# Narrower node spans, late gathered pairs and one closing norm in a two-layer graph network

## The chip, the cores and the metric

One core of one Trainium2 chip runs the kernel. The metric is the device time of one execution in microseconds (us). Beside it one execution was profiled; all rows below are of that one, with times counted from the start of its span.

## The reference

The graph has 3125 nodes with 16 features each and 103,125 edges, sorted by their target node (`dst`); every edge has a source, 16 attributes and one of 90 types. Two layers follow each other, each added to its input and normalized:

```python
# layer 0: two rounds of "sum the sources of each target, then two small matrices"
agg = segment_sum(x[src], dst)            # (3125, 16)
h   = relu((agg + (1+eps)*x) @ wa + ba) @ wb + bb
x   = layernorm(x + log_softmax(second_round(relu(h))))
# layer 1: one matrix per edge type, weighted by a scalar logit per edge
e   = [x[src] @ Ws.T, edge_attr @ Ws.T, x[dst] @ Ws.T] @ Wa.T
msg = (x[src] @ W_rel[edge_type]) * e
x   = layernorm(x + segment_sum(msg, dst))
```

## The kernel before

Edges are cut into 806 tiles of 128 in their sorted order, so that a tile touches only a few neighbouring target nodes. A test of the inputs at the start (the differences `slack`, compared with the constants `bound`) sets a flag: only if every tile keeps within the spans given to it does the fast path run, otherwise a general path that gathers from a table per edge.

**Window stage (about 34 to 245 us).** 203 groups of four tiles each build a count matrix of sources against targets. In 29 chunks of seven groups VectorE writes one-hot rows by comparing keys with a ruler: `window_keys` (L1062) once for each of the four tiles of a group, `window_lows` (L1068) and the keys of the previous tile (L1077). TensorE multiplies them (L1544, L1547) and ScalarE copies each group's result into the count matrix (L739). A tile's key row covers a span of nodes (`SPANS`: 8, 10, 12 and 12 of them) times 25 blocks of sources, hence 200, 250, 300 and 300 columns. Each chunk is written in two halves (four and three groups), and a half is overwritten only when TensorE has read the one before. Dense products follow as soon as count columns are complete.

**Between (245 to 306 us).** Edge attributes are multiplied down to a logit, softmax and layer norm make x2, the tables for layer 1 are written.

**Chunk stage (306 to 855 us).** Layer 1 runs in 31 chunks of 13 pairs of tiles. Of each chunk seven pairs take their source rows by matrix products on TensorE (`gather_window`, L1710, 24 matmuls a pair), and the other six by twelve indirect DMAs that GpSimd issues (`gather_window_rows`, L638) into one of two buffers `x_rows`. For every chunk SyncE broadcasts the target logits with 13 small DMAs from `b_tab` (`spread_dst_logits`, L532) and one larger row `rem_tab` (`spread_digits`, L520). VectorE's `messages(n, k)` then does, in this order: type one-hots (L1370), for each of seven windows a masking (`mask`, L1391) and a sum (`pick_x`, L1396), between them the gathered pairs ("dma": scale L1400 at window 0, factor L1406, weight L1413, two outer products L1419 at windows 2 and 3), the source one-hots of the next chunk (L1361 at windows 1, 4, 4 and 5), and at the end the same four steps for the seven TensorE pairs ("pe"). TensorE sums the outer products by type (`fill`, L1730, seven fills a chunk, fp32) and then by target (`sum_chunk`, L1740). ScalarE copies the fills (L845) and adds the sums at their places (L862, L863), which it loads as register values first (`sum_places`, L850).

The order is kept by semaphores. `s_outer` counts finished halves of a chunk's outer products, two a chunk: GpSimd starts chunk n's gathers at 2n-3 (chunk n-2 has read its buffer), SyncE starts chunk n's logits at 2n-2 (all of chunk n-2), and SyncE's queue is in order, so the `rem_tab` row of chunk n+1 stands behind the 13 logits of chunk n. TensorE runs per chunk: four gather windows of this chunk and three of the next, each followed by a fill of the chunk before, the sum of the chunk before that after the first window. `mask` of a window frees the PSUM bank of a later gather window.

**End (855 to 888 us).** `fold_nodes` (L1775) turns the sums into node rows, in two parts: blocks 0 to 19 (`EARLY`) as soon as their sums stand, blocks 20 to 24 after the last chunk; each is added to x2 and normalized by `layer_norm` (L1196 to L1204) with a square root on ScalarE (L868, L905) and written by its own DMA (L582, L584 and L585).

A pair's two tiles have spans of 8 and 10 nodes out of 12 (`PAIR_SPANS`), so that the two forms of a fill matmul have 128 and 160 columns, the outer products 7 or 6 times as many.

TensorE's order at the end is: windows of chunk 30 with the fills of 29, fold of blocks 0 to 19, sum of chunk 29 with the fills of 30, sum of chunk 30, fold of blocks 20 to 24.

Of the kernel before, what the change touches and what calls it, by code (L numbers as in the profile page):

```python
# [6 lines left out]
BF16 = mybir.dt.bfloat16  # L7
FP16 = mybir.dt.float16
I32 = mybir.dt.int32
ALU = mybir.AluOpType  # L10
# [3 lines left out]
P = 128  # L14
# [26 lines left out]
G = 2  # L41
W = 12
WINDOWS = TILES // G
# [13 lines left out]
DSTS = NODES + W - 1  # L57
# [14 lines left out]
SPANS = ((0, 8), (2, 12), (5, 17), (8, 20))  # L72
HALVES = ((0, 4), (4, 7))
HALF_KEYS = CA * sum(b - a for a, b in SPANS) * NC
# [8 lines left out]
EARLY_CHUNKS = -(-GA * (AFTER[4] + 1) // (CW * G))  # L83
assert EARLY_CHUNKS < WCHUNKS - 1
# [29 lines left out]
def build_gnn(nc, x, src, dst, attr, etype, eps1, w1a, b1a, w1b, b1b, eps2, w2a, b2a, w2b, b2b,  # L114
# [14 lines left out]
    with ctx:  # L129
# [52 lines left out]
        window = sb("window", [P, n_lo + n_key + n_prev], BF16)  # L182
        win_lo = window[:, 0:n_lo].rearrange("p (t k) -> p t k", k=P)
        win_key, at = [], n_lo
        for a, b in SPANS:
            n = CA * (b - a) * NC
            win_key.append(window[:, at:at + n].rearrange("p (j k) -> p j k", j=CA))
            at += n
        win_prev = window[:, at:].rearrange("p (k j c) -> p k j c", k=2, j=CA)
# [5 lines left out]
        def pane(n):  # L195

            at, cells[0] = cells[0], cells[0] + 2 * n
            assert cells[0] <= n_lo + n_key + n_prev, cells[0]
# [6 lines left out]
        assert cells[0] <= n_lo + n_key + n_prev  # L205
# [36 lines left out]
        slack = carve([P, 8 * EDGE_BLOCKS]).rearrange("p (k b) -> p k b", k=8)  # L242
        bound = carve([P, 8 * EDGE_BLOCKS]).rearrange("p (k b) -> p k b", k=8)
# [58 lines left out]
        by_type = carve([RELS, 2 * F * CW * W]).rearrange("r (k i w d) -> r k i w d", k=2, i=F, w=CW)  # L302
# [144 lines left out]

        def sorted_flag(eng):
# [4 lines left out]
        def _(sp):  # L453
# [128 lines left out]
            sp.dma_start(out[0:EARLY * P, :].rearrange("(c p) f -> p c f", p=P), tA[:, 0:EARLY, :]).then_inc(s_out, 16)  # L582
            sp.wait_ge(s_res, 2)
            sp.dma_start(out[EARLY * P:top, :].rearrange("(c p) f -> p c f", p=P), tA[:, EARLY:NC - 1, :]).then_inc(s_out, 16)  # L584
            sp.dma_start(out[top:NODES, :], tA[0:NODES - top, NC - 1, :]).then_inc(s_out, 16)  # L585
            sp.wait_ge(s_out, 48)
# [3 lines left out]
        def _(pool):  # L590
# [64 lines left out]
        def _(act):  # L655
# [183 lines left out]
            def copy_fill(n, k, i):  # L839

                a, b = FILLS[i]
# [3 lines left out]
                act.copy(by_type[:, k, :, a:b, :], PS[FILL_BANK[i]][0:RELS, 0:(b - a) * W * F].rearrange(  # L845
# [10 lines left out]
            def copy_sum(n, j, at):  # L856

                o = PS[OUT_BANK][:, j * W:(j + 1) * W]
# [4 lines left out]
                nc.scalar.copy(sums[:, bass.ds(at + 1, W - 1)], o[:, 1:W]).then_inc(s_c3, 1)  # L863

            def root_of_early():

# [1014 lines left out]
```

## Time and profile before

| | us |
|---|---|
| median of 3 runs (lowest, highest) | 892.34 (891.32, 893.25) |
| the profiled execution | 889.62 |
| its span in the trace | 887.6 |
| TensorE busy (matmuls) | 737.9, 83% |
| VectorE busy | 736.6, 83% |
| ScalarE busy | 440.7, 50% |
| GpSimd busy | 399.4, 45% |

TensorE and VectorE have the same share of busy time, but not in the same places: VectorE is full in the first third of the span, TensorE from 345 us to 855 us. The shares must therefore be read by stage.

### The profile page before, as it was taken

What the parts mean: (1) busy time and instruction counts of PE and PEld (TensorE: products, weight loads), DVE (VectorE), ACT (ScalarE), POOL (GpSimd) and SP (SyncE); (2) the same over time, 40 slices, a digit from 0 to 9 for tenths busy, and PEclk for the clock granted to TensorE, in tenths of its full rate; (3) what the DMA queues carried; (4) which work ended last, traced back from release to release, by engine and by line L of the source; (5) the groups of instructions that cost most, each with busy time, mean ns of one, the idle gap of its engine ahead of it and who ended that gap; (6) DMA issues with size and microseconds to landing.
All of it is one profiled execution on the core that took longest, in us unless ns stands there. A gap on an engine that the chain in (4) does not pass through costs nothing.

```text
span 887.6 us, 27639 instructions
## 1 busy us (share of the span) xinstructions
PE 737.9 (83%) x9597; PEld 644.7 (73%) x9597; DVE 736.6 (83%) x1416; ACT 440.7 (50%) x1491; POOL 399.4 (45%) x380
## 2 busy tenths in 40 slices
PE   2366677677688328999999999999999999999993
PEld 2244444444433227999999999999999999999992
DVE  3899989999869819888898898899889889989941
ACT  2265666766623302355555555555555555555533
POOL 1300000000000377777767777776777777677200
PEclk9999999999989569999999999999999999999986
DMA  4000000000036120211111121121121111111100
GB/s 96 15 1 1 1 2 1 1 1 1 2 134 206 22 35 9 57 33 32 36 47 31 33 52 31 31 54 30 31 54 30 31 36 49 31 33 43 16 3 11
DMA packets 92037, 30.23 MB, mean 34 GB/s; under 512 B 77484, under 2 KB 86277, under 8 KB 91984
## 3 DMA queue, kind: packets, MB, share of 16 engines
q1 hardware_dynamic: 77800, 25.79, 11.2%
q0 software_dynamic: 11904, 3.26, 3.3%
q10 hardware_dynamic: 2280, 0.52, 0.3%
q8 instruction: 28, 0.46, 0.2%
q14 instruction: 25, 0.20, 0.1%
HBM read 28.76 MB, written 0.75 MB: 33 GB/s over the span
## 4 chain that ended last, share of the span: by engine, by line
PE 66%; DVE 21%; issue 5%; DMA 3%; ACT 2%; POOL 1%; ACTq 1%; DVEq 0%; SPq 0%; POOLq 0%
PE ps L1710 31%; PE ps L1730 23%; DVE window L1062 9%; PE ps L1740 4%; DVE window L1068 4%; PE ps L1544 4%; PE ps L1573 2%; DVE window L1098 2%; DVE window L1101 2%; POOL arena L638 1%; DMA arena<-x_tab,src_row 1%; PE ps L1775 1%; DVE window L1077 0%; DMA arena<-in_L_gnn_b2b 0%; DMA window<-in_edge_attr 0%
## 5 line engine op out<-in xcount | busy, mean ns | idle before, releaser
L638 POOL DMA_INDIRECT arena<-x_tab,src_row x372 | 389.3, 1047 | 407.5 <-DMA x_tab<-arena 270.7
L1710 PE MATMUL ps<-arena 128*128 128x119 bf16 x5208 | 322.8, 218 | 28.6 <-DVE arena L1391 20.0
L1710 PEld LDWEIGHTS ps<-arena 128*128 128x128 bf16 x5208 | 306.3, 99 | 37.4 <-DVE arena L1391 20.5
L1730 PE MATMUL ps<-arena 128*90 128x128 f32 (+1 forms) x1612 | 239.3, 291 | 0.0
L845 ACT COPY arena<-ps 90x384 f32<-90x384 f32 (+1 forms) x217 | 98.0, 451 | 223.0 <-PE ps L1730 215.9
L1730 PEld LDWEIGHTS ps<-arena 128*90 128x90 f32 x1612 | 191.6, 159 | 7.6 <-issue 7.6
L1544 PE MATMUL ps<-window 128*128 128x300 bf16 (+2 forms) x812 | 116.3, 287 | 61.0 <-DVE window L1068 60.7
L739 ACT CAST arena<-ps 128x500 f32 x203 | 121.4, 598 | 77.6 <-PE ps L1547 58.4
L1419 DVE TENSOR_TENSOR arena<-arena,ps 128x768 f32<-128x768 f32 (+1 forms) x124 | 136.6, 1122 | 1.1
L1062 DVE TENSOR_TENSOR window<-iota_hi,doubled 128x800 bf16<-128x800 f16 (+1 forms) x232 | 131.6, 627 | 0.3 <-PE ps L1547 0.3
L1544 PEld LDWEIGHTS ps<-window 128*128 128x128 bf16 x812 | 64.7, 100 | 92.0 <-DVE window L1068 71.5
L1391 DVE TENSOR_TENSOR arena<-ps,arena 128x238 f32<-128x238 f32 x217 | 87.2, 402 | 48.0 <-PE ps L1710 44.1
L862 ACT ACTIVATE arena<-ps,arena 128x1 f32 x403 | 105.0, 261 | 28.3 <-issue 3.9
L1396 DVE TENSOR_REDUCE arena<-arena 128x34 f32<-128x238 f32 x217 | 86.9, 400 | 6.4
L1361 DVE TENSOR_SCALAR arena<-arena,lane 128x1792 bf16<-128x1792 f16 x124 | 85.8, 714 | 0.0
L837 ACT CAST arena<-arena 128x2340 f32<-128x2340 bf16 x31 | 66.3, 2139 | 7.7 <-DVE arena L1370 7.7
L863 ACT COPY arena<-ps 128x11 f32 x403 | 64.3, 160 | 0.0
L1068 DVE TENSOR_TENSOR window<-iota_hi,doubled 128x2048 bf16<-128x2048 f16 (+1 forms) x58 | 62.7, 1081 | 0.0
L1740 PE MATMUL ps<-arena 90*32 90x156 f32 x992 | 40.8, 305 | 2.4 <-ACT arena L863 1.9
L1370 DVE TENSOR_TENSOR arena<-iota_hi,arena 128x2340 bf16<-128x2340 f16 x31 | 42.7, 1376 | 0.0
L1547 PE MATMUL ps<-window 128*128 128x25 bf16 x202 | 36.4, 180 | 0.0
L1740 PEld LDWEIGHTS ps<-arena 90*32 90x32 f32 x992 | 29.7, 111 | 6.8 <-ACT arena L845 2.2
(181 smaller groups left out, 396.8 us busy)
## 6 DMA issues: line engine op xcount, KB each, us to landing
arena<-rem_tab SPq DMA_DIRECT2D x31, 448.0 KB
arena<-b_tab SPq DMA_DIRECT2D x403, 6.0 KB
window<-in_edge_attr SPq DMA_DIRECT2D x12, 512.0 KB, 4.0
arena<-x_tab,src_row POOLq DMA_INDIRECT x372
arena<-in_dst SPq DMA_DIRECT2D x1, 384.0 KB
arena<-in_src SPq DMA_DIRECT2D x1, 384.0 KB
arena<-in_edge_type SPq DMA_DIRECT2D x1, 384.0 KB
arena<-const_check ACTq DMA_DIRECT2D x1, 320.0 KB, 4.1
```

What stands on the lines that cost most here:

```text
L638: pool.indirect_dma_start(x_rows[:, k, j, :], None, x2_tab, bass.IndirectOffsetOnAxis(ap=src_row[:, t:t + 1], axis=0),).then_inc(s_r3[k], 16)
L739: nc.scalar.copy(counts[:, :, bass.ds(at[j], WA)], PS[j % SLOTS_A][:, 0:WA * NC].rearrange("p (d c) -> p c d", c=NC)).then_inc(s_cop, 1)
L845: act.copy(by_type[:, k, :, a:b, :], PS[FILL_BANK[i]][0:RELS, 0:(b - a) * W * F].rearrange("r (w d i) -> r i w d", w=b - a, i=F)).then_inc ...
L862: nc.scalar.activation(sums[:, bass.ds(at, 1)], o[:, 0:1], ACT.Identity, bias=sums[:, bass.ds(at, 1)])
L1062: last = v.tensor_tensor(win_key[q][:, a:b, :].rearrange("p j (k w) -> p j k w", w=2), ruler(cols, b - a, d0 * NC), pairs(keys[:, a:b, q, ...
L1068: return v.tensor_tensor(win_lo[:, GA * a:GA * b, :].rearrange("p t (k w) -> p t k w", w=2), ruler(P, GA * (b - a)), pairs(doubled[:, k, G ...
L1391: v.tensor_tensor(picked[:, w % 2], g4, m4.broadcast_to([P, G, FX, HC]), ALU.mult).then_inc(s_mask, 1)
L1419: return v.tensor_tensor(outer[q][:, k, ws].rearrange("p w (d i) -> p w d i", i=F), got[:, :, q:q + 1, 0:F].broadcast_to([P, m, b - a, F]) ...
L1544: last = mm(slot[:, d0 * NC:d1 * NC], win_lo[:, GA * j + q, :], win_key[q][:, j, :], start=(q == 0), stop=(q == GA - 1 and g == 0), skip_g ...
L1710: last = mm(PS[b][:, q * FX * HC:(q + 1) * FX * HC], src_oh[:, k, i // 3, t * P:(t + 1) * P], x2_parts[:, i // 3, i % 3].rearrange("p f h ...
L1730: last = mm(PS[FILL_BANK[i]][0:RELS, at + d0 * F:at + d1 * F], type_f[:, k, G * j + q, :], outer[q][:, k, j, :], start=(q == 0), stop=(q = ...
L1740: last = mm(PS[OUT_BANK][h:h + 2 * F, 0:CW * W], w_out[:, i, :], by_type[:, k, i].rearrange("r w d -> r (w d)"), start=(i < 4), stop=(i >= ...
```

## The change

It has four parts.

1. The spans get narrower: `SPANS` from 8, 10, 12, 12 to 7, 9, 10, 12 nodes (the key rows rounded up to even columns, `KEYS` = 176, 226, 250, 300), `PAIR_SPANS` from 8 and 10 to 7 and 9 out of `WS` = 11 instead of 12 nodes. Fill matmuls then have 112 and 144 columns, sums 143 instead of 156; the logits and location one-hots keep 12 columns.
2. The test at the start bounds the last target of a tile itself instead of the first target of the next tile; two lines of `slack` and `bound` are added, which keep the old bound for the whole group and pair.
3. In chunks 0 and 1 the gathered pairs' four steps move behind the TensorE pairs. Those of chunk 0 run in chunk 1 after the window `HELD_AT` = 3, those of chunk 1 at its end. The first fills of chunk 0 then begin with the TensorE pairs, and GpSimd waits before chunk 2 for `s_outer` of 2 instead of 1.
4. At the end the early fold moves behind the last sum; `sum_chunk(29)` stands between fills 2 and 3 of chunk 30. Both folds are added and summed by block, and one `normalize` over all 25 blocks replaces the two, with one square root; the output leaves in two DMAs instead of three.

The core of the diff:

```diff
+WS = 11
-PAIR_SPANS = ((0, 8), (2, 12))
+PAIR_SPANS = ((0, 7), (2, 11))
+FIRST_FILLS = FILLS[3:] + FILLS[:3]
-SPANS = ((0, 8), (2, 12), (5, 17), (8, 20))
+SPANS = ((0, 7), (2, 11), (6, 16), (8, 20))
+KEYS = tuple(-(-(b - a) * NC // 2) * 2 for a, b in SPANS)
...
-            v.tensor_tensor(slack[:, 2, :], of_group, following, ALU.subtract)
+            v.tensor_tensor(slack[:, 2, :], of_group, tail, ALU.subtract)
+            v.tensor_tensor(slack[:, 8, :], of_group, following, ALU.subtract)
-            v.tensor_tensor(slack[:, 4, :], of_pair, following, ALU.subtract)
+            v.tensor_tensor(slack[:, 4, :], of_pair, tail, ALU.subtract)
+            v.tensor_tensor(slack[:, 9, :], of_pair, following, ALU.subtract)
...
-                    pool.wait_ge(s_outer, 2 * n - 3)
+                    pool.wait_ge(s_outer, max(2 * n - 3, 2))
...
-                act.wait_ge(s_var, 2)
-                nc.scalar.activation(st2[:, 0:EARLY], st1[:, 0:EARLY], ACT.Sqrt).then_inc(s_sqrt, 1)
...
+            def gathered_pairs():
+                if held:
+                    locations(QW, CW)
+                    dve.wait_ge(s_pick, 5)
+                dve.wait_ge(s_r3[k], 8 * DT * (n - k + 2))
+                scale("dma", by_dma, landed)
+                factors("dma", by_dma)
+                weights("dma", by_dma)
+                outer_product("dma", by_dma, landed, 0)
+                outer_product("dma", by_dma, landed, 1).then_inc(s_outer, 2 if held else 1)
...
                 for w in range(QW):
                     mask(w)
-                    if w == 0:
+                    if w == 0 and not early:
...
                     pick_x(w)
+                    if early:
+                        if held and w == HELD_AT:
+                            held()
...
-                messages(0, 0)
-                messages(1, 1)
+                messages(1, 1, held=messages(0, 0))
...
+            def normalize(o, i, k):
+                chain(v.tensor_scalar(st1[:, :], st1[:, :], 1.0 / F, None, ALU.mult))
+                chain(v.tensor_tensor(i, i, row(st1), ALU.subtract))
+                chain(v.tensor_tensor(tB, i, i, ALU.mult))
+                chain(v.tensor_reduce(st1[:, :], tB, AX.X, ALU.add))
+                v.tensor_scalar(st1[:, :], st1[:, :], 1.0 / F, EPS, ALU.mult, ALU.add).then_inc(s_var, 1)
+                dve.wait_ge(s_sqrt, k)
+                chain(v.reciprocal(st2[:, :], st2[:, :]))
+                return v.tensor_tensor(o, i, row(st2), ALU.mult)
...
                 chain(v.tensor_tensor(tA[:, a:b, :], by_node[h], x2N[:, a:b, :], ALU.add))
-                layer_norm(tA[:, a:b, :], tA[:, a:b, :], 2 + h, a, b).then_inc(s_res, 1)
+                chain(v.tensor_reduce(st1[:, a:b], tA[:, a:b, :], AX.X, ALU.add))
+            normalize(tA, tA, 2).then_inc(s_res, 1)
...
+                for i in range(NF):
+                    if i == LAST_SUM_AT:          # 3
+                        sum_chunk(WCHUNKS - 2, 1)
+                    fill(WCHUNKS - 1, 0, i)
+                sum_chunk(WCHUNKS - 1, 0)
                 pe.wait_ge(s_mask, WCHUNKS * QW)
-                pe.wait_ge(s_c3, EARLY_CHUNKS * CW + 1)
+                pe.wait_ge(s_c3, (WCHUNKS - 1) * CW + 1)
                 fold_nodes(0, 0, EARLY)
-                gather_and_sum(WCHUNKS, 1, here=False, ahead=False)
-                sum_chunk(WCHUNKS - 1, 0)
```

## Rows read from the trace of the kernel before

**Rows 1.** Stages: stretch, length, then busy time (and count) of each engine, TensorE's clock, DMA

```profile
34.00:240.00 206.00, 138.27 (x1235) 91.79 (x1236) 190.23 (x326) 126.42 (x245) 0.00 (x0) 0.98 0.01 2
450.00:800.00 350.00, 350.00 (x5154) 337.32 (x5153) 310.28 (x635) 187.47 (x775) 256.64 (x246) 1.00 0.18 37
```

**Rows 2.** VectorE's groups by shape: count, busy us, mean ns, idle us before

```profile
L1062 DVE TENSOR_TENSOR window<-iota_hi,doubled 128x1200 bf16<-128x1200 f16 x58 | 42.6, 774 | 0.0
L1062 DVE TENSOR_TENSOR window<-iota_hi,doubled 128x750 bf16<-128x750 f16 x29 | 15.6, 539 | 0.0
L1419 DVE TENSOR_TENSOR arena<-arena,ps 128x1120 f32<-128x1120 f32 x31 | 40.7, 1312 | 0.0
L1419 DVE TENSOR_TENSOR arena<-arena,ps 128x768 f32<-128x768 f32 x31 | 29.3, 944 | 0.0
```

**Rows 3.** VectorE's waits in the window stage, 34 to 245 us

```profile
DVE window L1077 <- PE ps L1547: 12.6, 13, 1.9
```

**Rows 4.** Chain that ended last, steady chunks and end: start us, us, what

```profile
360.93 1.31 PE ps L1710 x24
840.31 1.31 PE ps L1710 x24
841.62 1.20 PE ps L1740 x32
849.92 3.46 PE ps L1730 x28
```

**Rows 5.** TensorE's weight loads in a stretch of 0.1 us

```profile
640.02 0.24 PEld L1730 LDWEIGHTS ps<-arena 128*90 128x90 f32 x2
```

**Rows 6.** GpSimd's gathers: their group on the page, their wait for VectorE

```profile
L638 POOL DMA_INDIRECT arena<-x_tab,src_row x372 | 389.3, 1047 | 407.5 <-DMA x_tab<-arena 270.7
POOL arena L638 <- DVE arena L1419: 24.8, 23, 2.3
```

**Rows 7.** Timeline around chunks 0 to 2: start us, us, engine, line, [idle before <- releaser]

```profile
302.21 18.79 SPq L532 DMA_DIRECT2D arena<-b_tab  x26
317.28 0.94 POOL L638 DMA_INDIRECT arena<-x_tab,src_row  x1 [0.30 <-issue]
329.75 0.22 DVE L1400 TENSOR_TENSOR arena<-arena 128x12 f32<-128x12 f32 x1 [20.38 <-DMA arena<-x_tab,src_row]
335.75 1.20 POOL L638 DMA_INDIRECT arena<-x_tab,src_row  x1 [2.32 <-DVE arena L1419]
340.50 2.32 DVE L1419 TENSOR_TENSOR arena<-arena,ps 128x896 f32<-128x896 f32 x2
344.86 0.16 DVE L1400 TENSOR_TENSOR arena<-arena 128x12 f32<-128x12 f32 x1
345.79 6.83 SPq L532 DMA_DIRECT2D arena<-b_tab  x13
360.74 0.17 DVE L1400 TENSOR_TENSOR arena<-arena 128x12 f32<-128x12 f32 x1 [0.60 <-DMA arena<-b_tab]
```

**Rows 8.** Timeline of the end

```profile
839.06 0.16 DVE L1400 TENSOR_TENSOR arena<-arena 128x12 f32<-128x12 f32 x1
854.89 0.16 ACT L863 COPY arena<-ps 128x11 f32 x1
863.12 0.47 ACT L845 COPY arena<-ps 90x384 f32<-90x384 f32 x1 [8.08 <-PE ps L1730]
870.30 0.16 ACT L863 COPY arena<-ps 128x11 f32 x1
874.47 0.26 ACT L862 ACTIVATE arena<-ps,arena 128x1 f32 x1 [3.90 <-issue]
880.26 2.18 PE L1775 MATMUL ps<-fold_cols,arena 128*128 128x16 f32 x10 [8.39 <-ACT arena L863]
882.48 0.24 DVE L1491 TENSOR_TENSOR window<-ps,arena 128x80 f32<-128x80 f32 x1 [11.06 <-PE ps L1775]
884.99 0.40 SPq L584 DMA_DIRECT2D out<-window  x1
```

More of the change, by code:

```diff
@@ L71 @@
 TILES_A = GROUPS * GA
-SPANS = ((0, 8), (2, 12), (5, 17), (8, 20))
+SPANS = ((0, 7), (2, 11), (6, 16), (8, 20))
+KEYS = tuple(-(-(b - a) * NC // 2) * 2 for a, b in SPANS)
 HALVES = ((0, 4), (4, 7))
-HALF_KEYS = CA * sum(b - a for a, b in SPANS) * NC
+HALF_KEYS = CA * sum(KEYS)
 DSTS_A = NODES + WA + 1
@@ L446, in build_gnn, with fills @@
         block = ctx.enter_context(nc.Block())
+        def fills(n):
+            return FIRST_FILLS if isinstance(n, int) and n == 0 else FILLS
         def sorted_flag(eng):
@@ L839, in copy_fill @@
             def copy_fill(n, k, i):
-                a, b = FILLS[i]
+                a, b = fills(n)[i]
                 act.wait_ge(s_m, NF * n + i + 1)
@@ L1373, in _, with messages @@
             STEPS = QW + 6
-            def messages(n, k, ahead=True):
+            done = [0]
+            def messages(n, k, ahead=True, held=None):
                 order = {}
+                early = isinstance(n, int) and n < 2
                 def step(name, ins):
-                    order[name] = len(order) + 1
+                    done[0] += early
+                    order[name] = done[0] if early else len(order) + 1
                     ins.then_inc(s_w3, 1)
                 def after(name):
-                    dve.wait_ge(s_w3, n * STEPS + order[name])
+                    dve.wait_ge(s_w3, order[name] if early else n * STEPS + order[name])
                 def mask(w):
@@ L1454, in messages @@
                 after(("x", QW - 1))
+                if early:
+                    dve.wait_ge(s_b3[k], 8 * CW * (n - k + 2))
                 scale("pe", by_pe, x_src)
@@ L1458, in messages @@
                 outer_product("pe", by_pe, x_src, 0)
-                outer_product("pe", by_pe, x_src, 1).then_inc(s_outer, 1)
+                last = outer_product("pe", by_pe, x_src, 1)
+                if held:
+                    gathered_pairs()
+                else:
+                    last.then_inc(s_outer, 1)
+                if early:
+                    return gathered_pairs
                 assert len(order) == STEPS
@@ L1543, in window_chunk @@
                         for q, (d0, d1) in enumerate(SPANS):
-                            last = mm(slot[:, d0 * NC:d1 * NC], win_lo[:, GA * j + q, :], win_key[q][:, j, :], start=(q == 0),
+                            last = mm(slot[:, d0 * NC:d1 * NC], win_lo[:, GA * j + q, :], win_key[q][:, j, 0:(d1 - d0) * NC], start=(q == 0),
                                       stop=(q == GA - 1 and g == 0), skip_group_check=True)
@@ L1715, in fill @@
             def fill(n, k, i):
-                a, b = FILLS[i]
+                a, b = fills(n)[i]
                 if i == 0:
                     pe.wait_ge(s_typec, n + 1)
-                    pe.wait_ge(s_outer, 2 * n + 1)
-                if a == 0:
-                    pe.wait_ge(s_outer, 2 * n + 2)
+                if a in (0, QW):
+                    pe.wait_ge(s_outer, 2 * n + (1 if i == 0 else 2))
                 if FILL_BEFORE[i] < i:
@@ L1844, in shape_constants @@
     bound = np.stack([np.full(tile.shape, -1.0), -low, high - 1, np.zeros(tile.shape), pair_high - 1,
-                      np.where(tile == 0, 0.0, free), whole, -pair_low], 1)
+                      np.where(tile == 0, 0.0, free), whole, -pair_low,
+                      np.full(tile.shape, float(WA)), np.full(tile.shape, float(WS))], 1)
     bound = np.where(tile[:, None, :] < TILES, bound, free).astype(np.float32)
```

82 lines of the change are left out of this document (37 added, 45 removed).

## The prediction

> **What bounds the kernel now.** I read the view by stages first. From 34 to 240 us VectorE is busy 190.2 of 206 us and TensorE 138.3; from 450 to 800 us TensorE is busy all 350 us at the full clock of 2.4 GHz (1.00), VectorE 310.3 and GpSimd 256.6 [rows 1]. So narrower compares are worth something in the first stage and narrower fp32 fills in the last. In the gap between, around chunks 0 and 1, VectorE stands still for 20.4 us in one wait [rows 7].
>
> Second, the chain: in the chunk stage it runs through TensorE alone. The fourth window of chunk 2 starts at 360.93 us and that of chunk 30 at 840.31, so a chunk takes 479.38 / 28 = 17.12 us [rows 4].
>
> Third, engines that would be next. GpSimd's 372 gathers take 389.3 us; of the 407.5 us idle before them 270.7 is the start and 24.8 waits for VectorE, so 112.0 is its own gap between gathers [rows 6]. That is (389.3 + 112.0) / 31 = 16.17 us a chunk; the 23 waits swallowed a gap of 0.30 each, 0.22 a chunk. GpSimd's own beat is therefore 16.4 us, only 0.7 under the chunk's 17.12. The change leaves those gathers as they are.
>
> **Part 1a, spans of tiles.** VectorE's compares cost (774 - 539) / 450 = 0.522 ns per column element [rows 2]. A chunk of seven groups loses 7 x (24 + 24 + 50) = 686 elements: 0.358 us, over 29 chunks 10.4 us. It counts in full where VectorE sets the beat. In 13 chunks VectorE also waited for TensorE, 12.6 us in all [rows 3]; there TensorE's 100 columns fewer a group (0.042 us at 2.4 GHz, four groups 0.17) and the first half's compares (0.20) lie on the path, 0.37. I take 9.8 us. Ends: 5.7 (only 16 chunks gain) and 10.7. The two new `slack` lines and the larger constant lie before VectorE's wait for the first targets: 0 us, at worst 0.2.
>
> **Part 1b, spans of pairs.** 28 fill matmuls of 144 columns on the mean take 3.46 us, 123.6 ns each or 0.858 ns a column [rows 4]. With 128 columns on the mean each loses 13.7 ns; a chunk has 52: 0.71 us. The sum (32 matmuls, 1.20 us, 156 columns to 143) loses 0.10. If weight loads set the beat the gain would be nil, but the second fp32 load starts 0.24 - 0.16 = 0.08 us after the first [rows 5], below the 0.096 that 112 columns need. TensorE's own beat becomes 17.12 - 0.81 = 16.31 us. VectorE's outer products lose 416 elements at (1312 - 944) / 352 = 1.05 ns [rows 2], 0.43 us of its 310.3 / 350 x 17.12 = 15.2: it stays below. So GpSimd, at 16.4, comes to the front, and the gain of a chunk is 0.72, not 0.81.
>
> **Part 3, chunks 0 and 1.** Before, VectorE stood 20.4 us at the first scale until 329.75, for gathers whose last one was issued at 317.28: they land 11.5 us after that issue ended [rows 7]. The change puts other work there. But three things queue behind. First, chunk 1's window 1 needs the `rem_tab` row of chunk 2, which stands in SyncE's queue behind 26 logit DMAs. Thirteen of them took 360.74 - 345.79 = 14.95 us to land, so 26 from 302.21 on last until about 332 [rows 7]. Only then come windows 2 and 3 and chunk 0's gathered pairs, about 2.3 and 2.7 us: `s_outer` reaches 2 at about 337. Second, GpSimd now waits for just that. It started chunk 2 at 335.75 before [rows 7]; now between 333.7 (its own queue) and 338, I take 337. Third, chunk 2's rows must land before its scale: 337 + 16.1 (a beat without its last gap) + 8 = 361.1. The lag of 8 us is my choice between the ends 0 and 11.5 (chunk 0), nearer to the only lag that a row shows but below it, since there 26 logit DMAs were in flight, twice a chunk's number. So chunk 2's scale stays near the 360.74 of before [rows 7]: the 20 us stall turns into a shorter one at chunk 2. Worth 0 to 1 us, not 10; ends -3 and +8.
>
> What GpSimd then does sets the rest. It begins chunk 3 at 337 + 16.4 = 353.4 and runs without waits: chunk 30 from 353.4 + 27 x 16.4 = 796.2, ended at 812.3, landed at 820.3 with the lag of 8 (823.8 with 11.5; with less, TensorE takes over). TensorE alone would allow 360.7 + 1 + 28 x 16.31 - 1.3 = 817. The scale of chunk 30 was at 839.06 [rows 8]. I take 820.5: the chunk stage gains 18.5 us, between 15 and 22.
>
> The logits are the third stream at this beat: chunk 0's outers end at 342.82, chunk 2's logits land at 360.74, 17.9 later [rows 7]. A beat of 16.4 plus the 2.04 us from the outers to the next chunk's scale at 344.86 offers 18.4. It fits, but barely; it is a rival.
>
> **The Trainium skill against the rows.** The page "DMA: Bandwidth & Descriptors", section "Anatomy of one DMA — SWDGE (gpsimd) path", fits a DMA at about 2.0 us fixed plus its bytes over 436 GB/s, with nothing for what is queued before it. By that both streams would land some 2 us after their last issue and neither would hold a chunk; the sum would be rival A's. The trace does not agree: 11.5 us for the gathers of chunk 0, and 14.95 us for 13 logit DMAs issued in 6.83 [rows 7].
>
> **Part 4, the end.** ScalarE is the path: before, the early fold kept TensorE from chunk 30's fills, whose first copy came at 863.12 after 8.08 us idle [rows 8]. Without the fold ScalarE starts when its 13 places are loaded, about 4 us (the 3.90 before 874.47 is one such load [rows 8]) after the last copy of chunk 28 at 855.05 [rows 8]: 859.0, 4.1 us earlier. Fills narrower by 0.8 us in that last chunk bring 0.8 more. Then all is as before: copies and sums 7.3 us (863.12 to 870.46 [rows 8]), sum of chunk 30, the next load of places, 13 sums. The early fold of 40 matmuls (10 take 2.18 us [rows 8], so up to 8.7) runs beside that load and those sums, 870.46 to 880.26, 9.8 us less the sum's 1.2: just hidden; what it lasts longer comes late one for one. Then the price: from the fold's end to the output DMA took 884.99 - 882.48 = 2.51 us; the single norm works on 25 blocks instead of 5, four steps of 320 elements more at 1.05 ns, 0.34 each, and 0.13 for a longer reciprocal: 4.0. Its output of 192 KB leaves at the end, not in two parts: between 0 and 3 us more, I take 1.6. Sum 4.9 - 1.5 - 1.6 = 1.8 us gain; ends -1 and 4.
>
> **The sum.** 9.8 + 18.5 + 1.8 = 30.1 us. The profiled execution has 889.62 us, 2.0 above its span, so the changed one 859.5. The median of the runs is 892.34, 2.7 higher; from it 862.2.
>
> **The rivals.** (A) TensorE sets the beat: gathers and logits keep up. Chunk stage 839.06 - 817 = 22, total 33.6: 858.7. For: TensorE is the only engine that never idles from 450 to 800 us. Against: GpSimd's 16.4. (B) The logits hold the beat: if they need 19 us instead of 17.9, the beat can't fall below 16.9, the chunk stage gains 28 x 0.22 = 6, total 18: about 874; with 18.75 us, 869. For: chunk 2 waited for them, 0.60 us [rows 7]. Against: no such waits to speak of later, and VectorE, held, catches up since TensorE has worked ahead. (C) Window stage: another engine takes over and only 5 us come: 867. (D) Slower: the new key rows of 176 and 226 elements cost VectorE its fast compare. Then 2814 elements a chunk at twice 0.522 ns are 1.47 us more, 42.6 us in 29 chunks: 892.3 + 42.6 - 30.1 = 904.8. It decides from about 1.04 us a chunk on. Against: 250-column rows, no better aligned, lie on the same line: 539 ns for 750 elements and 774 for 1200 [rows 2]. (E) The change does not do what it says: a tile of these inputs breaks the narrower test and the general path runs. It gathers 3 x 806 tiles at 1.25 us or more, over 3000 us. By counting the sorted targets of the inputs, the four tiles reach at most 5, 9, 13 and 17 nodes where 6, 10, 15 and 19 are allowed, so this is very unlikely.
>
> **How the numbers follow.** Forecast 0.55, 862.2; A 0.15; B 0.17; C 0.09; D 0.02; E 0.01; no measurable change 0.01. What a measurement of this kernel can tell from no change is about 0.2%, 1.8 us. The range from 855 to 873 takes in A, C, half of B and the bounds of lag and end. Faster 0.96, same 0.01, slower 0.03.
>
> **What would show it.** The compares of 704 and 904 elements near 515 and 620 ns; the window stage ending near 235 us. Fills at about 110 ns. GpSimd's waits for VectorE gone after chunk 2, its chunks 16.4 us apart, and VectorE's scale waiting for gathers now and then. A wait of some us at chunk 2's scale. At the end a first fill copy that no longer waits 8 us. Wrong would be: scale waits for logits in most chunks (B), TensorE without idle time (A), or a chunk 2 that starts 5 us earlier.

## The result and the profile after

The changed kernel takes 862.72 us (median of 4 runs, 856.87 to 864.41) against 892.09 us: a ratio of 0.9657, with an interval from 0.9632 to 0.9683. A second set of six runs, beside some of its variants, gave 861.36 us (859.11 to 863.86) and 0.9652 (0.9622 to 0.9681). Forecast were 862.2 us in a range from 855 to 873. The total was hit, but not by its terms: the window stage brought less than forecast, the chunk stage and the end more. The profiled execution took 864.41 us with a span of 862.5.

The view by stages, as in [rows 1] (start and end, length, then busy time and count of TensorE, its weight loads, VectorE, ScalarE, GpSimd; TensorE's granted clock, DMA share, GB/s):

```profile
34.00:240.00 206.00, 141.42 (x1241) 97.18 (x1241) 181.41 (x328) 126.57 (x246) 0.00 (x0) 0.90 0.01 2
450.00:800.00 350.00, 348.98 (x5385) 337.84 (x5384) 311.08 (x662) 191.82 (x813) 260.62 (x256) 1.00 0.18 39
```

In the first stage VectorE is busy 8.8 us less than before, as the narrower compares should make it, but TensorE is busy 3.2 us more at a clock of 0.90 instead of 0.98 and about the same count of instructions. In the second, TensorE is no longer busy all the time, though it idles only 1.0 of the 350 us.

VectorE's compares by shape (count, busy us, mean ns), to set beside [rows 2]; forecast were 515 and 620 ns:

```profile
L1061 DVE TENSOR_TENSOR window<-iota_hi,doubled 128x904 bf16<-128x904 f16 x29 | 18.0, 622 | 0.0
...
L1061 DVE TENSOR_TENSOR window<-iota_hi,doubled 128x704 bf16<-128x704 f16 x29 | 15.0, 518 | 0.0
```

The waits of the whole execution (engine, tile and line, what was waited for: us, times, longest), to set beside [rows 3, 6, 7]:

```profile
DVE arena L1405 <- DMA arena<-x_tab,src_row: 29.0, 15, 9.8
...
DVE window L1076 <- PE ps L1579: 20.8, 19, 2.4
...
POOL arena L642 <- DVE arena L1424: 3.1, 3, 1.7
```

VectorE waits more for TensorE in the window stage (20.8 us in 19 waits, before 12.6 in 13), and 15 times for gathered rows at its scale, where the kernel before had one long wait at chunk 0 [rows 7]. GpSimd all but stopped waiting for VectorE (before 24.8 us in 23 [rows 6]).

The timeline at the seams carries the account below: the end of the window stage, GpSimd's first gather, a wait of chunk 1 for the `rem_tab` row of chunk 2, GpSimd's first gather of chunk 2, the scale of chunk 2 and that of chunk 30. In the kernel before, the window stage ends with

```profile
245.52 0.23 DVE L1215 MEMSET window<- 128x200 uint32 x1 [3.15 <-PE ps L1547]
```

the first gather starts at 300.91 us, and the later places stand in [rows 7, 8]. In the changed kernel:

```profile
246.12 0.23 DVE L1216 MEMSET window<- 128x200 uint32 x1 [4.35 <-PE ps L1579]
...
302.77 1.65 POOL L642 DMA_INDIRECT arena<-x_tab,src_row  x1 [272.17 <-DMA x_tab<-arena]
...
333.31 0.69 DVE L1362 TENSOR_SCALAR arena<-arena,lane 128x1792 bf16<-128x1792 f16 x1 [5.81 <-DMA arena<-rem_tab]
...
338.39 1.20 POOL L642 DMA_INDIRECT arena<-x_tab,src_row  x1 [1.65 <-DVE arena L1424]
...
360.15 0.17 DVE L1405 TENSOR_TENSOR arena<-arena 128x12 f32<-128x12 f32 x1 [9.80 <-DMA arena<-x_tab,src_row]
...
818.40 0.16 DVE L1405 TENSOR_TENSOR arena<-arena 128x12 f32<-128x12 f32 x1
```

The window stage ends 0.6 us later than before, though its bounding engine has less to do. The next table has the same places for every kernel that is told of here; all times are us from one profiled execution each, the columns after the first are distances from seam to seam, and "clock" is TensorE's from 34 to 240 us (to 230 in the rows marked *).

| kernel | window stage ends | clock | to first gather | to scale 2 | to scale 30 | to the end |
|---|---|---|---|---|---|---|
| before | 245.52 | 0.98 | 55.4 | 59.8 | 478.3 | 48.6 |
| changed | 246.12 | 0.90 | 56.7 | 57.4 | 458.3 | 44.1 |
| changed, again | 240.84 | 0.91 | 55.7 | 58.7 | 458.2 | 45.7 |
| narrow tiles alone, on before | 241.50 | 0.91 | 56.0 | 59.9 | 478.5 | 47.0 |
| changed, wide tiles | 246.70 | 0.97 | 56.0 | 57.5 | 458.6 | 44.4 |
| changed, idle matmuls everywhere | 239.91 | 1.00 | 57.2 | 56.0 | 459.0 | 44.3 |
| changed, idle matmuls where no dense block is | 237.74 | 0.98 | 56.5 | 59.0 | 458.5 | 44.5 |
| changed, pairs not held | 238.52 | 0.95 | 55.5 | 59.1 | 458.5 | 45.9 |
| changed, wide pairs | 243.87 | 0.87* | 55.8 | 58.2 | 476.9 | 46.0 |
| changed, 11 gathers | 239.80 | 0.93* | 56.2 | 58.0 | 455.8 | 45.7 |
| changed, light fills | 241.53 | 0.91* | 56.4 | 58.1 | 453.5 | 44.5 |
| changed, both lighter | 239.93 | 0.90* | 55.8 | 57.5 | 442.4 | 45.7 |
| changed, old end | 238.77 | 0.95* | 55.2 | 57.6 | 457.7 | 47.0 |
| changed, idle matmuls and fold in pieces | 236.35 | 1.00* | 55.6 | 56.5 | 457.8 | 43.9 |

The first profile is an extreme here. Nine of these kernels run the narrower window stage without idle matmuls; they end it at 238.5 to 246.1 us, the middle one at 240.84. Against the 245.52 of the kernel before that middle one gained 4.7 us of the 9.8 forecast.

### The profile page after: what moved, and what is told of

Same layout as the page of the kernel before. It is cut to its first block, busy times and chain, and to the rows that moved or that the text cites. A ratio compares the mean times of both kernels' runs of the same rounds, so it can differ in the third digit from the quotient of the medians.

```text
span 862.5 us, 27636 instructions
## 1 busy us (share of the span) xinstructions
PE 720.5 (84%) x9597; PEld 631.1 (73%) x9597; DVE 708.6 (82%) x1412; ACT 434.7 (50%) x1490; POOL 392.0 (45%) x380
## 4 chain that ended last, share of the span: by engine, by line
PE 35%; POOL 24%; DVE 18%; issue 12%; DMA 5%; SPq 2%; ACT 2%; ACTq 1%; DVEq 0%
POOL arena L642 24%; PE ps L1742 13%; PE ps L1761 8%; DVE window L1061 7%; PE ps L1576 7%; DVE window L1067 4%; PE ps L1605 2%; PE ps L1771 2%; SPq L538 2%; DMA window<-in_edge_attr 2%; DVE window L1097 1%; DMA arena<-x_tab,src_row 1%; DVE window L1100 1%; PE ps L1806 1%; DMA arena<-rem_tab 1%
## 5 line engine op out<-in xcount | busy, mean ns | idle before, releaser
L642 POOL DMA_INDIRECT arena<-x_tab,src_row x372 | 381.8, 1026 | 398.3 <-DMA x_tab<-arena 272.2
L1761 PE MATMUL ps<-arena 128*90 128x112 f32 (+1 forms) x1612 | 218.1, 278 | 3.0 <-ACT arena L849 3.0
L849 ACT COPY arena<-ps 90x352 f32<-90x352 f32 (+1 forms) x217 | 94.6, 437 | 206.4 <-PE ps L1761 185.2
L1761 PEld LDWEIGHTS ps<-arena 128*90 128x90 f32 x1612 | 175.2, 159 | 10.5 <-issue 7.6
L1576 PE MATMUL ps<-window 128*128 128x175 bf16 (+3 forms) x812 | 118.0, 296 | 56.9 <-DVE window L1067 56.7
L1424 DVE TENSOR_TENSOR arena<-arena,ps 128x784 f32<-128x784 f32 (+1 forms) x124 | 123.0, 1014 | 1.1
L1061 DVE TENSOR_TENSOR window<-iota_hi,doubled 128x704 bf16<-128x704 f16 (+1 forms) x232 | 121.3, 585 | 0.9 <-PE ps L1579 0.9
L867 ACT COPY arena<-ps 128x10 f32 x403 | 64.0, 159 | 0.0
L1771 PE MATMUL ps<-arena 90*32 90x143 f32 x992 | 36.6, 288 | 2.0 <-ACT arena L867 2.0
L1405 DVE TENSOR_TENSOR arena<-arena 128x14 f32<-128x14 f32 (+1 forms) x62 | 10.9, 176 | 32.5 <-DMA arena<-x_tab,src_row 29.0
```

Source lines behind the costliest of these rows:

```text
L642: pool.indirect_dma_start(x_rows[:, k, j, :], None, x2_tab, bass.IndirectOffsetOnAxis(ap=src_row[:, t:t + 1], axis=0),).then_inc(s_r3[k], 16)
L1061: last = v.tensor_tensor(win_key[q][:, a:b, :].rearrange("p j (k w) -> p j k w", w=2), ruler(cols, b - a, d0 * NC), pairs(keys[:, a:b, q, ...
L1424: return v.tensor_tensor(outer[q][:, k, ws].rearrange("p w (d i) -> p w d i", i=F), got[:, :, q:q + 1, 0:F].broadcast_to([P, m, b - a, F]) ...
L1576: last = mm(slot[:, d0 * NC:d1 * NC], win_lo[:, GA * j + q, :], win_key[q][:, j, 0:(d1 - d0) * NC], start=(q == 0), stop=(q == GA - 1 and ...
L1761: last = mm(PS[FILL_BANK[i]][0:RELS, at + d0 * F:at + d1 * F], type_f[:, k, G * j + q, :], outer[q][:, k, j, :], start=(q == 0), stop=(q = ...
```

## The experiments

**Where did the window stage's 10 us go?** The suspect is TensorE's clock. In the changed kernel's timeline of TensorE one pause and the groups around it look like this: groups of four matmuls take 0.57 us, then TensorE pauses 2.24 us for VectorE, and after that the same groups take 0.95 to 0.97:

```profile
46.66 0.57 PE L1576 MATMUL ps<-window 128*128 128x175 bf16 x4
...
49.47 0.97 PE L1576 MATMUL ps<-window 128*128 128x175 bf16 x4 [2.24 <-DVE window L1067]
50.24 0.23 PE L1579 MATMUL ps<-window 128*128 128x25 bf16 x1
50.31 0.95 PE L1576 MATMUL ps<-window 128*128 128x175 bf16 x4
...
53.24 0.57 PE L1576 MATMUL ps<-window 128*128 128x175 bf16 x4
```

The view by windows gives the granted clock: 0.50, which is 1.2 GHz, just behind that pause; 1.00, which is 2.4 GHz, in a later chunk that kept it; and 0.71 on the mean of the chunk behind that one, after which VectorE waits for TensorE:

```profile
50.00:52.00 2.00, 2.00 (x14) 1.51 (x13) 2.00 (x4) 1.18 (x2) 0.00 (x0) 0.50 0.00 0
...
102.05:108.24 6.19, 3.35 (x35) 2.73 (x35) 6.19 (x12) 4.26 (x9) 0.00 (x0) 1.00 0.00 0
...
108.24:114.51 6.27, 4.03 (x31) 3.15 (x32) 6.27 (x12) 4.02 (x8) 0.00 (x0) 0.71 0.01 3
...
115.43 0.25 DVE L1076 TENSOR_TENSOR window<-iota_hi,doubled 128x182 bf16<-128x182 f16 x1 [0.92 <-PE ps L1579]
```

In the chunk that kept its clock TensorE is busy 3.35 of 6.19 us; a chunk of the kernel before at full clock had 3.64 of 6.55:

```profile
52.50:59.05 6.55, 3.64 (x35) 2.80 (x35) 6.55 (x12) 4.42 (x9) 0.00 (x0) 1.00 0.00 0
```

So the narrower spans make VectorE faster and TensorE a little idler, busy 54% of such a chunk instead of 56%. Four runs were made to see whether this costs the gain.

First, the narrow tiles alone on the kernel before:

```
-SPANS = ((0, 8), (2, 12), (5, 17), (8, 20))
+SPANS = ((0, 7), (2, 11), (6, 16), (8, 20))
+KEYS = tuple(-(-(b - a) * NC // 2) * 2 for a, b in SPANS)
...
+            v.tensor_tensor(slack[:, 2, :], of_group, tail, ALU.subtract)
+            v.tensor_tensor(slack[:, 8, :], of_group, following, ALU.subtract)
```

> The kernel before with the narrower spans of the tiles alone (and their sharper test); pairs, chunks 0 and 1 and the end stay as they were. Theory 1, clock: the compares get shorter by 9 us in all, but TensorE, with less to do between its pauses, is granted its lower clock for more of the window stage (0.90 on the mean as in the changed kernel, 0.98 before), and VectorE waits for it; the stage ends at 243 to 247 us instead of 245.5 and the whole gains 0 to 3 us: 889 to 892. Theory 2, the step of the prediction: the stage ends near 236 and the whole gains 9.8 us: about 882; the late end in the profile of the changed kernel comes from its other parts.

Measured: 885.37 us (11 runs, 881.38 to 891.75) against 892.38, a ratio of 0.9931 (0.9901 to 0.9961). That lies between the two theories: 7 us are gained on the median, and the runs lie 10 us apart. The profiled one ends its window stage at 241.50, 4.0 us sooner than before, at a clock of 0.91, and VectorE waits for TensorE 17.9 us in 21 waits. Over the whole span, the run with the granted clock 0.951 took 881.38 us and those with 0.934 and 0.924 took 891.75 and 889.98, but not in strict order: another with 0.934 took 883.96.

Second, the changed kernel with the wide tiles back (the first line above reversed):

> The changed kernel with the tile spans of before. Theory 1, clock: TensorE's clock is back near 0.98 from 34 to 240 us, the stage ends near 245.5 as before, and the whole stays at 861 to 865 us: the narrower tiles were worth nothing. Theory 2: the stage ends 10 us later than with narrow tiles and the whole takes about 872.

Measured: 865.31 us (6 runs, 864.25 to 868.75), 0.9692 (0.9657 to 0.9726). The clock is back at 0.97, the waits at 13.5 us, the stage ends at 246.70. Against the changed kernel's ratio of 0.9652 the narrow tiles are worth 0.4%, some 3.6 us, with intervals that overlap; not nothing, as the clock theory had it in its strict form, and not 10.

Third, the changed kernel with work for TensorE in its pause:

```
+                    if h == 0 and n >= 1:
+                        pe.wait_ge(s_cop, n * CA - (CA - SLOTS_A) + 1)
+                        for _ in range(6):
+                            mm(PS[0][:, 0:P], ident[:, :], ident[:, :], start=True, stop=True, skip_group_check=True)
                     pe.wait_ge(s_oh, 2 * n + h + 1)
```

> The changed kernel with six idle fp32 matmuls of 128 columns (nothing reads their result) for TensorE in its pause of 2.2 to 2.4 us before each window chunk. Theory 1, clock: a busier TensorE keeps the full clock in the window stage (above 0.97 of 34 to 240 us), VectorE's waits for it fall from 20.8 us to under 12, the stage ends at 236 to 239 us, and the whole takes 853 to 857. Theory 2, the clock falls whatever TensorE does, or the idle matmuls delay the real ones by more than they bring: the stage ends at 246 us or later and the whole takes 862 or more.

Measured: 858.86 us (6 runs, 856.70 to 860.72), 0.9613 (0.9579 to 0.9648). The clock stays at 1.00 through the stage:

```profile
34.00:240.00 206.00, 171.35 (x1622) 129.91 (x1623) 183.26 (x331) 130.08 (x252) 0.00 (x0) 1.00 0.01 2
```

and the groups behind the six matmuls (recorded as 12) take 0.58 us again, with 0.16 us of waiting ahead of them in place of 2.24:

```profile
53.97 1.60 PE L1572 MATMUL ps<-ident 128*128 128x128 f32 x12 [0.33 <-ACT arena L743]
55.73 0.58 PE L1580 MATMUL ps<-window 128*128 128x175 bf16 x4 [0.16 <-DVE window L1067]
```

The stage ends at 239.91 and the whole lies above the 853 to 857 of theory 1, both a little later than expected: 14.2 us of VectorE's waits for TensorE are left, in 13 chunks.

Fourth, the same only where no dense block of the first layer (steps 0 to 12 of `block`) is near:

```
+                    near = any(0 <= g - AFTER[q] - 3 <= 12 for q in range(ND) for g in range(n * CA - 3, n * CA + 4))
+                    if h == 0 and n >= 1 and not near:
...
```

> The changed kernel with the six idle fp32 matmuls only before those window chunks in which no dense block of the first layer (five matmuls of 512 columns and what follows) lies near. Theory 1, clock: it keeps the full clock as with idle matmuls everywhere, without the delays of 1 to 2.5 us that these added in the chunks with dense blocks; the window stage ends at 236 to 239 us and the whole takes 855 to 858. Theory 2, those waits of VectorE come from the dense blocks alone: the stage ends at 240 us as with idle matmuls everywhere (239.9), and the whole takes 858 to 860.

Measured: 858.37 us (6 runs, 856.47 to 861.75), 0.9615 (0.9585 to 0.9645), beside 861.36 for the changed kernel in the same set of runs. The stage ends at 237.74, so theory 1 holds for the stage; the whole is no better than with idle matmuls everywhere. VectorE still waits 14.4 us for TensorE, in 11 chunks; ten of them are those right behind a chunk with dense blocks, the other is chunk 1. So matmuls that compute nothing bring TensorE's clock back to 0.98 and 1.00. The stage's end alone doesn't settle what that is worth, since 239.9 us lies among the 238.5 to 246.1 of the nine profiles without them and 237.7 just below. The traces taken chunk by chunk do (28 stretches, from one start of VectorE's L1077 or L1076, with the wait ahead of it, to the next): the granted clock is below 0.90 in 4 chunks of the kernel before, in 12 and 9 in the changed kernel's two profiles and in none with idle matmuls everywhere. VectorE's waits for TensorE right behind these chunks (at L1077 or L1076) are 1.2, 13.0, 7.3 and 0 us in all; behind all other chunks they are 11.4, 7.8, 10.0 and 14.2 us, most of them beside dense blocks. So the waits that came with the narrower tiles stand behind chunks at a lower clock, and what idle matmuls cost beside the dense blocks shows in the last number. Why one execution loses the clock in more chunks than another stays open.

**Who holds the chunks?** The forecast put GpSimd ahead of TensorE; rival A had TensorE alone, rival B the logits. First, what the narrower pairs bring at all:

```
-WS = 11
+WS = 12
...
-PAIR_SPANS = ((0, 7), (2, 11))
+PAIR_SPANS = ((0, 8), (2, 12))
```

> The changed kernel with the pair spans of before (windows of 12 columns, fills of 144 on the mean). The prediction's step: TensorE alone sets the beat of the chunks again at 17.08 to 17.12 us, VectorE's waits for gathered rows are gone, scale 2 to scale 30 takes 478 to 480 us, and the whole takes 880 to 884, so the narrower pairs carry nearly all of the gain. Rival: chunks stay near 16.4 us because the late finishing and not the narrower fills brought them down: 861 to 866.

Measured: 881.06 us (4 runs, 876.87 to 882.95), 0.9878 (0.9852 to 0.9904). From scale 2 to scale 30 it takes 476.86 us, 17.03 a chunk, against 458.25, 16.37, in the changed kernel: 0.66 us a chunk, 18.6 us. The late finishing brought little of it: the kernel before had 17.08.

Then the two engines were relieved, one at a time and together:

```
-                for j in range(DT):
+                for j in range(DT if n < 2 else DT - 1):
...
```

> The changed kernel with 11 gathers in place of 12 in each chunk from chunk 2 on (the rows of the twelfth are left out, so that part of the output comes from old rows). GpSimd's own beat falls from about 16.1 us to 14.8. The prediction's step, GpSimd holds the beat: the scales come 16.31 us apart (TensorE's own) instead of 16.37, and the waits of VectorE for gathered rows (29.0 us in 15) are gone; the scale of chunk 30 comes 2 us sooner after that of chunk 2. Rival A, TensorE holds it: the waits for gathered rows are gone too, but the distance from scale 2 to scale 30 stays within 0.5 us of 458.25. Rival B, the logits: the waits move to the logits and the distance stays.

```
-                for j in range(a, b):
+                for j in range(a, b - (i < 3 and not isinstance(n, int))):
```

> The changed kernel with six fill matmuls of 52 fewer in each chunk from 2 to 29 (the second window of three fills is left out, so that its products are old ones): TensorE's own beat falls by about 6 x 0.11 = 0.66 us to 15.65. Rival A, TensorE alone holds the beat: the distance from the scale of chunk 2 to that of chunk 30, 458.25 us, falls by 28 x 0.66 = 18.5. The prediction's step, GpSimd right beside it: the distance falls by 1 to 8 us, to GpSimd's own beat of 16.1 to 16.4, and TensorE gets idle. Rival B, the logits: it doesn't fall, and VectorE's waits are for logits.

> The changed kernel with both cuts at once: 11 gathers a chunk (GpSimd about 14.8 us a chunk) and 46 fill matmuls in place of 52 (TensorE about 15.6); the rows of the twelfth gather and the second window of three fills are left out, so those parts of the output come from old values. What is next in line shows. If nothing else holds the chunks, they go by TensorE: 28 x 15.62 = 437 us from scale 2 to scale 30. If the logits hold them (17 to 19 us from the outer products of one chunk to the landed logits of the next but one, so about 16.0 us a chunk), the distance is 445 to 452 us and VectorE's waits at the scale are for logits.

Measured from scale 2 to scale 30: 455.80 us with 11 gathers (16.28 a chunk), 453.46 with the lighter fills (16.20), 442.35 with both (15.80); the medians are 857.81, 854.37 and 846.51 us, of 2 runs each. The chain that ended last between 640 and 680 us shows the holder in that stretch (shares by engine and line). With 11 gathers it is TensorE alone:

```profile
by line: PE ps L1742 57.7%; PE ps L1761 37.1%; PE ps L1771 5.6%
```

with light fills GpSimd alone ("issue" is its gap from gather to gather):

```profile
by line: POOL arena L642 80.2%; issue 22.1%
```

and with both, the logits and the queue that issues them, with VectorE's work between (442.35 us is a little under the 445 to 452 expected for logits):

```profile
by line: DMA arena<-b_tab 50.8%; SPq L538 23.9%; issue 13.1%; DVE arena L1424 7.9%; SPq L533 6.8%; DVE arena L1362 6.6%; DVE arena L1396 4.9%; DVE arena L1401 2.1%; DVE arena L1411 1.6%; DVE ps L1418 1.6%; DVE arena L1405 0.7%; DVEq L1502 0
```

In the changed kernel itself, over 450 to 830 us, the chain runs through both in turn, GpSimd first and, from 640 us on, TensorE:

```profile
by line: POOL arena L642 31.8%; PE ps L1742 29.1%; PE ps L1761 19.0%; issue 11.6%; PE ps L1771 3.5%; DMA arena<-x_tab,src_row 3.0%; DVE arena L1362 0.7%; DVE arena L1424 0.5%; DVE arena L1396 0.4%; DVE arena L1401 0.1%; DVE arena L1411 0.1%
```

So three streams stand within 0.6 us of each other: TensorE at 16.28 with GpSimd relieved, GpSimd at 16.20 with TensorE relieved, the logits at 15.8. Relieving either of the first two alone brings little, from 16.37 to 16.28 or 16.20, since the other stands right behind it. Rival A's claim that the fills' whole saving would come through falls with the light fills: 4.8 us of 18.5.

**What is the late finishing worth?** The changed kernel with the gathered pairs of chunks 0 and 1 in their old place:

```
-            return FIRST_FILLS if isinstance(n, int) and n == 0 else FILLS
+            return FILLS
...
-                    pool.wait_ge(s_outer, max(2 * n - 3, 2))
+                    pool.wait_ge(s_outer, 2 * n - 3)
...
-                messages(1, 1, held=messages(0, 0))
+                messages(0, 0)
+                messages(1, 1)
```

> The changed kernel with the gathered pairs of chunks 0 and 1 in their old place (the first fills and GpSimd's wait for chunk 2 as before, too). The prediction's step: late finishing is worth 0 to 1 us, since GpSimd's and SyncE's queues start chunk 2 no sooner: 861 to 865 us, the first scale of chunk 2 at 360 to 362. Rival: the late finishing is what lets chunk 2 start on time with the narrower pairs, and without it the stall of 20 us at the first scale comes back on the path: 870 or more, the scale of chunk 2 at 366 or later.

Measured: 860.72 us (6 runs, 859.04 to 866.18), 0.9650 (0.9611 to 0.9689): no difference from the changed kernel's 0.9652. VectorE's waits at the first scales of chunks 0 and 2 show what happens (its timeline without the late finishing):

```profile
322.66 0.17 DVE L1405 TENSOR_TENSOR arena<-arena 128x12 f32<-128x12 f32 x1 [19.96 <-DMA arena<-x_tab,src_row]
...
353.11 0.17 DVE L1405 TENSOR_TENSOR arena<-arena 128x12 f32<-128x12 f32 x1 [0.95 <-DMA arena<-b_tab]
```

A stall of 20 us at chunk 0 and 1 at chunk 2; in the changed kernel, none to speak of at chunk 0 and 9.80 at chunk 2. From the first gather to the scale of chunk 2 it is 59.1 us without the late finishing and 56.0 to 59.0 in the kernels with it and the same pairs: 0 to 3 us, which the runs can't tell from nothing.

**What is the new end worth?** The changed kernel with the old end:

```
...
-                for i in range(NF):
-                    if i == LAST_SUM_AT:
-                        sum_chunk(WCHUNKS - 2, 1)
-                    fill(WCHUNKS - 1, 0, i)
-                sum_chunk(WCHUNKS - 1, 0)
                 pe.wait_ge(s_mask, WCHUNKS * QW)
-                pe.wait_ge(s_c3, (WCHUNKS - 1) * CW + 1)
+                pe.wait_ge(s_c3, EARLY_CHUNKS * CW + 1)
                 fold_nodes(0, 0, EARLY)
+                gather_and_sum(WCHUNKS, 1, here=False, ahead=False)
+                sum_chunk(WCHUNKS - 1, 0)
```

> The changed kernel with the end of before: the early fold ahead of the last chunk's fills, two norms, three output DMAs. The prediction's step: from the scale of chunk 30 to the last instruction it takes 1.8 us longer than the changed kernel's 44.1 to 45.7 (with ends of -1 and 4), so 46 to 48, and the whole 862 to 866. Rival: the new end is worth all of what the two profiles show, 48.58 - 44.12 = 4.5 us, so 48.6 and 865 to 867; the other rival is that the narrower fills alone brought that, so 44 to 45 and no difference.

Measured: 861.82 us (5 runs, 858.20 to 864.76), 0.9688 (0.9670 to 0.9706). From the scale of chunk 30 to the end it takes 47.0 us, the changed kernel 44.1 and 45.7: the new end is worth 1.3 to 2.9 us. The ratio lies 0.36% above the changed kernel's, the same way, with intervals that overlap.

Last, the idle matmuls (three where a dense block is near, six elsewhere) with the early fold cut in pieces, two blocks behind the next to last sum, one ahead of the last fill, five behind it, twelve behind the last sum:

> The changed kernel with idle matmuls before each window chunk (six, or three where a dense block is near), and at the end with the early fold of 20 blocks cut in pieces: eight blocks go into TensorE's waits in and behind the last chunk's fills, twelve stay behind the last sum. Theory: the window stage ends at 237 to 239 us at a clock of 0.98 or more, the fold of the twelve is done before ScalarE's last sums (0.5 us late in the changed kernel), the end gains 0.3 to 1.2 us, and the whole takes 854 to 858, below both kernels and below the idle matmuls alone (858.4). Rival: the pieces keep the last chunk's fills and so ScalarE waiting, and the end is 1 to 3 us longer: 858 to 861.

Measured: 853.78 us (5 runs, 851.88 to 855.52), 0.9591 (0.9578 to 0.9604). The twelve blocks behind the last sum are written to columns of the bank that belong to earlier blocks there, so part of the output is changed, while number and size of the instructions are the same; the time stands for the order, not for a version to use. The window stage ends at 236.35 us at a clock of 1.00. The fold is done at 836.1 us, 3 us before the last sums, but the end takes 43.9 us, 0.2 to 1.8 less than in the changed kernel: the ten matmuls behind the last sums and the norm are the path either way. The versions with the idle matmuls alone, 858.4 and 858.9 us, keep the whole computation and are 2.5 to 3.0 us under the changed kernel's 861.36, with intervals that overlap; only the kernel with the fold in pieces, up to 0.9604, lies clear of the changed kernel's 0.9622 to 0.9681.

## Why the prediction was right, and where it was not

The account by its own terms, in us gained:

| term | forecast | first profile | second profile |
|---|---|---|---|
| window stage, up to its end | 9.8 | -0.6 | 4.7 |
| from there to the scale of chunk 30 | 18.5 | 21.3 | 21.0 |
| from there to the end | 1.8 | 4.5 | 2.9 |
| sum, span | 30.1 | 25.1 | 28.5 |

The forecast also carried the 2.7 us by which the median of before lay above its profiled execution; the changed kernel's first profile lay 1.7 above its own median. So 862.2 against 862.72 is partly luck: one term too large, two too small, and an offset.

**Spans of tiles: the price was right, the place was not.** The compares took 518 and 622 ns as worked out, and where the clock held, a chunk took 6.19 us (with idle matmuls, from 58.22 to 64.41 us) instead of 6.55: the 0.36 us of the sum. The step that failed is that it "counts in full where VectorE sets the beat", with TensorE's own time taken at the clock that it had before. [rows 1] gave 0.98 for the stage, which is a stage that lost its clock now and then; the step took it as fixed. With the narrower tiles TensorE's busy share of a chunk at full clock fell from 56% to 54%, its mean clock in the stage to 0.90, and VectorE's waits for it rose from 12.6 to 20.8 us instead of shrinking [rows 3]. The lower end of 5.7 us, "only 16 chunks gain", was not low enough for either profile of the changed kernel (-0.6 and 4.7). Rival C (another engine takes over, 5 us) named the right outcome, without the mechanism. The most that was had, at a clock of 1.00, was 9.2 us (245.52 - 236.35).

**Spans of pairs: right, but for the one holder.** TensorE's own beat came out as worked out, 16.31 us, from the fifth window of one chunk to that of the next in the chain (start, us, what; left out are the other windows and fills between):

```profile
643.28 1.31 PE ps L1742 x24
644.60 0.90 PE ps L1761 x8
...
657.44 1.11 PE ps L1771 x32
658.55 1.04 PE ps L1761 x8
659.59 1.31 PE ps L1742 x24
```

A fill's eight matmuls take 0.90 us, 112 ns each where 110 were forecast, and the sum fell to 1.11 us, as forecast from [rows 4]. That GpSimd alone comes to the front, at 16.4, was half right: it and TensorE stand level. GpSimd's gathers begin 16.34 and 16.38 us apart in the changed kernel's two profiles (chunk 3 to chunk 30), its beat with TensorE relieved is 16.20, TensorE's own 16.28 to 16.31, and the two hold the chain in turn. The gain of a chunk is 0.66 to 0.72 us against the 0.72 forecast. The bound "between 15 and 22" for the stage held the 21. Rival A's 22 lies nearer to it than the forecast's 18.5, and its sign, TensorE without idle time, was nearly there (1.0 us idle in 350), but its condition, that the gathers keep up, was not: relieving TensorE by 18.5 us brought 4.8.

**Logits.** Rival B was rightly held back: "it fits, but barely" is what the run with both engines relieved shows, where the logits hold the chunks at 15.8. The price of 17.9 us from the outer products to the landed logits, against the 18.4 that a beat of 16.4 offers, was good enough to rank them third: a beat of 15.80 plus the 2.04 of the prediction is 17.84.

**Chunks 0 and 1: right.** Worth 0 to 1 was forecast, 0 to 3 measured. The reason was the right one: GpSimd began chunk 2 at 35.6 us after its first gather (36.1 forecast; before 34.8), because chunk 1 still waited for the `rem_tab` row of chunk 2 behind the 26 logit DMAs, until 333.31, and GpSimd for chunk 1; and "the 20 us stall turns into a shorter one at chunk 2": 9.80 us, for gathered rows. The rows landed sooner than forecast, 6.2 us behind the last issue (353.97 us) where a lag of 8 was taken: 21.8 us from GpSimd's start to the scale instead of 24.1, 2.3 us, which is the largest part of what the stretch gained beyond the 18.5; the chunks behind it gave 1.2 more (458.25 us to scale 30, 820.5 - 361.1 = 459.4 forecast), and 1.3 were lost ahead of the first gather.

**The end: right in size, with one step off.** ScalarE's first copy of chunk 30 came 17.7 us after its scale instead of 24.1 [rows 8], 6.4 us sooner where 4.9 were forecast. The fold was not quite hidden. In the changed kernel the timeline of the end is

```profile
836.05 0.46 ACT L849 COPY arena<-ps 90x352 f32<-90x352 f32 x1 [2.72 <-PE ps L1771]
...
842.77 1.18 PE L1771 MATMUL ps<-arena 90*32 90x143 f32 x32 [1.96 <-ACT arena L867]
...
843.88 9.93 PE L1806 MATMUL ps<-fold_cols,arena 128*128 128x16 f32 x50
...
851.19 0.16 ACT L867 COPY arena<-ps 128x10 f32 x1
...
851.85 0.49 DVE L1522 TENSOR_TENSOR window<-ps,arena 128x320 f32<-128x320 f32 x1 [19.50 <-PE ps L1806]
...
853.92 0.24 DVE L1522 TENSOR_TENSOR window<-ps,arena 128x80 f32<-128x80 f32 x1 [1.06 <-PE ps L1806]
...
857.92 0.41 SPq L588 DMA_DIRECT2D out<-window  x1
```

The 50 matmuls (two records for each of the 25 blocks) take 0.20 us each at a granted clock of 0.54 (844 to 853 us); in the kernel before the first 40 took 5.48 us, 0.14 each, at 0.81 (853.3 to 858.6 us). Here the first 40 end only when VectorE takes their result at 851.85, 0.5 us after the last sums at 851.35. The time from the fold's end to the output DMA was forecast at 4.0 us and took 4.0 (853.9 to 857.92).

**The lags.** The page "DMA: Bandwidth & Descriptors" of the Trainium skill, section "Anatomy of one DMA — SWDGE (gpsimd) path", with its 2.0 us and bytes over 436 GB/s, would have made rival A the forecast. It speaks of DMAs that GpSimd issues, so of the gathers and not of the logits, which SyncE issues. The runs side with the rows: chunk 2's rows landed 6.2 us behind their last issue, VectorE waited 29.0 us for gathered rows in the changed kernel, and the logits come in front as soon as the other two are relieved. What a gather or a logit DMA takes with nothing queued ahead of it was not tried.

## What to carry to other kernels

Where one engine bounds a stage and TensorE follows it with pauses, shortening that engine's work can lower TensorE's clock, here from 0.98 to 0.91, and with it about half of the gain can go: look at TensorE's granted clock chunk by chunk, price the chunk at the lower clock too, and try idle matmuls in the pause. Before narrowing the engine that is busy all the time, work out the own beat of each of the others that take part in the loop; here three streams lay within 0.6 us, so each cut was worth only what lay between it and the next. And a long stall at the head of a pipeline is worth nothing if the queues behind it start no sooner.

## What the runs showed of the hardware

TensorE's clock differs with the work around it: the same matmuls took 0.57 or 0.95 us a group within one chunk, narrower tiles alone brought the stage's mean from 0.98 to 0.91, and six idle matmuls of 1.60 us in the pause brought it to 1.00. Executions of one program, the one with narrow tiles alone, lie 10 us apart (881.38 to 891.75 us); that the clock makes all of this is not shown, since only one of them has a trace.

GpSimd makes a pause of its own at the sixth gather of chunks 9, 18 and 27, 108 gathers apart. In the changed kernel, where the first two are on the chain that ended last, its timeline has

```profile
459.27 1.06 POOL L642 DMA_INDIRECT arena<-x_tab,src_row  x1 [3.50 <-issue]
...
605.48 0.94 POOL L642 DMA_INDIRECT arena<-x_tab,src_row  x1 [3.18 <-issue]
...
754.55 0.94 POOL L642 DMA_INDIRECT arena<-x_tab,src_row  x1 [5.04 <-issue]
```

where its usual gap is 0.30. The kernel before has them at the same gathers (3.79, 1.43 and 1.75 us) and hid them behind TensorE. From chunk 3 to chunk 30 GpSimd's gathers begin 16.34 us apart in the changed kernel (354.28 to 795.49 us); the three pauses beyond the usual gap are 0.40 us of that (10.8 us over 27 chunks, an estimate from these lines). Without them it would have about 15.9, well below TensorE's 16.28. What they are was not tested.
